# A four-layer graph network kernel: the counted loops over edge groups are written out

## The chip, the cores and the metric

The kernel runs on one core of a Trainium2 chip, as one launch. The metric is the device time in microseconds (us) of that launch. Before the change it was 6823.67 us, the median of 3 runs (6816.05 to 6825.52).

The core's engines run at the same time and meet only through semaphores: TensorE (PE; its weight loads are listed as PEld), VectorE (DVE), ScalarE (ACT), GpSimd (POOL) and SyncE (SP). Each engine has a sequencer, written with a q behind the name (DVEq). It executes register, branch and wait instructions itself and hands the others to the engine.

## The reference, cut to what matters

6250 nodes with 128 features and 100000 edges sorted by destination go through four graph layers, each followed by a residual add and a layer norm:

```python
x = layernorm(x + L0(x, edge_attr_128, edge_weight, src, dst))  # product over a node's edges
x = layernorm(x + L1(x, edge_attr_20, edge_weight, src, dst))   # sum over edges into the src node
x = layernorm(x + L2(x, edge_index))                            # softmax over a node's edges
x = layernorm(x + L3(x, edge_attr_128, src, dst))               # the same, with mish and edge features
```

L0 multiplies, for each edge, the gathered source row, the edge features and a filter of the edge weight (two matmuls with softplus), and multiplies these up per destination. L1 makes a filter from 20 edge attributes and sums edges scattered by index. L2 and L3 compute four attention logits for an edge, a softmax over the edges of a destination, and the weighted sum of edge rows.

## The kernel before, in words

The edges are padded to 100352 and cut into NG = 98 groups of GE = 1024 edges, 8 tiles of 128 (GT = 8). Seven stages loop over the groups:

- `setup` counts the edges of each node from one-hots (L227 on VectorE, L345 on GpSimd).
- `filter_products` (layer 0): GpSimd gathers the source rows, 8 indirect DMAs a group (`gather_group`, L431). ScalarE computes exponentials and softplus, TensorE the matmuls and transposes. VectorE does L610, L615, L619, L625, L631, L636, L639 and the scan L644 for each group.
- `filter_sums` (layer 1): 8 indirect DMAs a group that add into four tables (L1140). VectorE writes their indices (L1100, L1102) once earlier scatters have landed.
- `attention_scores` (layer 2): gathers by L431 into as_G_a or as_G_b. VectorE adds the logits (L1289, L1292) once the gathers of the group have landed, and makes the one-hots of a later group with two tensor_scalar instructions (L1297).
- `weighted_sums` (layers 2 and 3): ScalarE builds one-hots (8 times L1602, then L1606), GpSimd weights the rows (L1617), TensorE multiplies (L1589), VectorE adds into the node table (L1640).
- `edge_attention` (layer 3): gathers by L431 into ea_G_a or ea_G_b. VectorE does L1401 once they have landed, then L1407, the one-hots L1412 (two instructions), L1416, L1419, L1422 and L1424.

Between them stand stages that are straight code: `node_stage` after each layer, `scan_masks` and `segment_softmax`.

Every buffer of a group exists twice, for even groups (names ending in _a, slot 0) and for odd ones (_b, slot 1). The order of work on an engine is that of its `step(s)` function: one step handles, for example, group s on one line and group s - 2 on another (`s.ago(2)`), which makes a software pipeline. Each instruction waits for counts on semaphores that follow from the group's number, and columns and DRAM rows are addressed with `bass.ds(t.n * GE, GE)`.

`over_groups(eng, body, lag)` runs the steps, in each engine's own program. The first 2 * PAIRS0 = 6 and the last `lag` are written out by Python, with constant numbers. The steps between are a counted loop of two steps a turn, 46 turns, in which `pair` is a register: wait values and addresses with it are computed by register instructions on the sequencer. `wait_pos` (L94) issues a wait and leaves it out where the count is a constant of 0 or less. In the loop the semaphore counts go on rising, so there is no barrier and no reset between turns.

The gathers of `filter_sums` and `attention_scores` for the node tables are waited for in `wait_ranked`: for a constant group number by one semaphore, inside the loop by the last two of six.

Of the kernel before, what the change touches and what calls it, by code (L numbers as in the profile page):

```python
# [29 lines left out]
NG = -(-E // GE)  # L30
# [22 lines left out]
PAIRS0 = 3  # L53
# [25 lines left out]

def over_groups(eng, body, lag):  # L80

    for i in range(2 * PAIRS0):
        body(Step(i // 2, i % 2))
    with eng.Fori(PAIRS0, NG // 2) as pair:
        body(Step(pair, 0))
        body(Step(pair, 1))
    for i in range(NG, NG + lag):
        body(Step(i // 2, i % 2))


# [52 lines left out]
def setup(nc, g, d):  # L143

    half = NT // 2
    with ExitStack() as c:
# [27 lines left out]
        with nc.Block() as block:  # L174
            @block.vector
            def _(eng):
# [44 lines left out]
                def one_hots(step):  # L221
                    t = step.ago(0)
                    if t is None:
# [3 lines left out]
                    eng.tensor_tensor(olo[:, t.slot], bcast(iota_b[:, :], 1, GT), bcast(lo[:, cols], 2, P),  # L227
                                      ALU.is_equal).then_inc(hot, 1)
                over_groups(eng, one_hots, 0)


# [30 lines left out]
            def _(eng):  # L262
# [32 lines left out]
                eng.wait_ge(consts, 8)  # L295
                eng.matmul(C[0:NB, 0:P], zero_b[:, 0:NB], zero_b[:, :], start=True, stop=False, skip_group_check=True)
                over_groups(eng, count, 0)

                eng.wait_ge(vec, at["totals"])
# [9 lines left out]
            @block.scalar  # L309
            def _(eng):  # L310

                eng.wait_ge(vec, at["ramp"])
                eng.activation(ta[:, :], tb[:, :], ACT.Sin, bias=half_pi[:, 0:1], scale=-float(np.pi)).then_inc(cut_sin, 1)
                eng.preload_act_table_set("natural_log_exp_and_others")

                eng.wait_ge(rel_t, 1)
                eng.copy(relc[:, :, :], A[0:SEGC, 0:SEGN * P].rearrange("t (k p) -> t k p", p=P)).then_inc(rel_sb, 1)
                eng.copy(keepc[:, :, :], g.psD[0:SEGC, 0:SEGN * P].rearrange("t (k p) -> t k p", p=P)).then_inc(rel_sb, 1)


                def one_hots(step):
                    t = step.ago(0)
                    eng.wait_ge(off_ok, t.n + 1)
                    wait_pos(eng, hot_hi, 2 * t.n)
                    eng.activation(off2[:, :, :], off[:, t.slot], ACT.Square).then_inc(hot_hi, 1)
                    eng.wait_ge(hot_hi, 2 * t.n + 1)
                    wait_pos(eng, counted, t.n - 1)
                    eng.activation(ohi[:, t.slot], off2[:, :, :], ACT.Relu, bias=1.0, scale=-1.0).then_inc(hot_hi, 1)
                over_groups(eng, one_hots, 0)
# [1412 lines left out]
```

## Time and profile before

| | |
|---|---|
| median of 3 runs | 6823.67 us (6816.05 to 6825.52) |
| the profiled execution | 6827.43 us |
| its span, first to last instruction | 6825.7 us |
| instructions | 92793 |
| PE / PEld busy | 4168.5 us (61%) / 3393.6 us (50%) |
| DVE busy | 3912.9 us (57%) |
| ACT busy | 3003.9 us (44%) |
| POOL busy | 4449.3 us (65%) |
| setup, and filter_products | 0.8 to 289.8 us, and 311.1 to 1437.5 us |
| filter_sums | 1623.4 to 3168.9 us |
| attention_scores, and weighted_sums of layer 2 | 3394.5 to 4459.1 us, and 4606.7 to 4982.7 us |
| edge_attention, and weighted_sums of layer 3 | 5144.9 to 6208.4 us, and 6347.6 to 6723.6 us |

Busy time is the time in which an engine itself executes; what its sequencer does is not in it. No engine is busy throughout, since the stages load them differently. A row of the order of time gives the start, the duration, the instruction by its line, and in brackets the idle time of the engine before it with what ended that. Where several instructions of one kind follow each other they are one row (x2), with the time of all.

### The profile page before, as it was taken

To read this page: it belongs to the slowest core of one execution; us is meant where nothing else is said; L and a number is where in the kernel's file an instruction comes from. 1 tells how busy PE (TensorE), PEld (TensorE's weight loads), DVE (VectorE), ACT (ScalarE), POOL (GpSimd) and SP (SyncE) were. 2 spreads that over 40 slices of the span, in tenths; PEclk is the share of its full clock that TensorE was granted. 3 is DMA by queue.
4 is the path that set the end of the run, shared out by engine and by line. 5 is a ranking of instruction groups with operands and counts; after the bars stand their busy time and mean duration, and the time that the engine had idled before them with its cause. 6 is when DMAs were issued, how large, how long until landed. Compare 5 with 4: busy or idle time off the path is not lost. (4 is left out here: it accounts for less than half of the span.)

```text
span 6825.7 us, 92793 instructions
## 1 busy us (share of the span) xinstructions
PE 4168.5 (61%) x22399; PEld 3393.6 (50%) x22400; DVE 3912.9 (57%) x6492; ACT 3003.9 (44%) x4664; POOL 4449.3 (65%) x3736
## 2 busy tenths in 40 slices
PE   5166666656888888884646666615545666662452
PEld 3133333335666666663546666614535666662452
DVE  9389999964555555553411111155555777777455
ACT  5188888832444444441100000008923555552793
POOL 8567777753888888884077777704537777772355
PEclk5589888866888888886555555559967888886897
DMA  0276667642555555554345555514415555552442
GB/s 9 63 224 217 214 215 217 213 123 72 91 96 91 91 93 94 91 91 74 83 108 128 132 131 130 129 54 138 142 37 149 170 176 173 174 173 66 127 144 68
DMA packets 970772, 855.36 MB, mean 125 GB/s; under 512 B 135880, under 2 KB 822240, under 8 KB 970714
## 3 DMA queue, kind: packets, MB, share of 16 engines
q1 hardware_dynamic: 733370, 592.34, 28.9%
q0 software_dynamic: 197568, 223.52, 18.3%
q10 hardware_dynamic: 39776, 38.80, 1.8%
q8 instruction: 27, 0.44, 0.0%
q14 instruction: 31, 0.25, 0.0%
HBM read 612.60 MB, written 241.73 MB: 125 GB/s over the span
## 5 line engine op out<-in xcount | busy, mean ns | idle before, releaser
L1140 POOL DMA_INDIRECT sums<-fs_total_b,fs_to_b x392 | 625.1, 1595 | 120.0 <-issue 102.1
L1140 POOL DMA_INDIRECT sums<-fs_total_a,fs_to_a x392 | 617.3, 1575 | 119.7 <-issue 93.2
L431 POOL DMA_INDIRECT G_a<-in_x,idx_a x392 | 407.0, 1038 | 193.3 <-issue 129.6
L1617 POOL TENSOR_TENSOR ws_msg_a<-ws_V_a,scores 128x1024 f32<-128x1024 f32 x98 | 187.4, 1912 | 515.4 <-DMA ws_V_a<-rows 321.8
L431 POOL DMA_INDIRECT ea_G_a<-table,ea_idx_a x392 | 411.9, 1051 | 141.0 <-issue 130.2
L431 POOL DMA_INDIRECT G_b<-in_x,idx_b x392 | 414.6, 1058 | 124.1 <-issue 124.1
L1534 ACT COPY sm_stage<-psA 112x896 f32<-112x896 f32 x2 | 1.8, 906 | 1094.0 <-PE psA L1514 1094.0
L1274 PE MATMUL psA<-xe,as_hotT_b 128*128 x1568 | 342.2, 355 | 209.8 <-DVE as_e L1289 209.8
L431 POOL DMA_INDIRECT as_G_a<-table_heads,as_idx_a x392 | 375.3, 958 | 130.5 <-issue 118.9
L431 POOL DMA_INDIRECT ea_G_b<-table,ea_idx_b x392 | 376.8, 961 | 119.4 <-issue 119.4
L431 POOL DMA_INDIRECT as_G_b<-table_heads,as_idx_b x392 | 374.2, 955 | 119.5 <-issue 119.2
L1274 PE MATMUL psA<-xe,as_hotT_a 128*128 x1568 | 342.1, 354 | 175.3 <-DVE as_e L1289 152.6
L1274 PEld LDWEIGHTS psA<-xe,as_hotT_b 128*128 128x128 f32 x1568 | 338.2, 332 | 213.9 <-issue 213.9
L1274 PEld LDWEIGHTS psA<-xe,as_hotT_a 128*128 128x128 f32 x1568 | 338.1, 332 | 179.3 <-issue 179.3
L1100 DVE TENSOR_TENSOR fs_away<-fs_away,fs_first 128x8 f32<-128x8 f32 x98 | 16.4, 167 | 617.1 <-DMA sums<-fs_total_b,fs_to_b 310.5
L1358 PE MATMUL psA<-ea_we,ea_ef_a 128*128 128x128 f32 x784 | 178.8, 420 | 252.5 <-DMA ea_ef_a<-in_ef 252.5
L1589 PE MATMUL psA<-ws_hot_a,ws_msg_a 128*128 128x128 f32 x1568 | 203.9, 284 | 200.4 <-DVE ws_acc_b L1640 152.6
L1358 PEld LDWEIGHTS psA<-ea_we,ea_ef_a 128*128 128x128 f32 x784 | 166.0, 322 | 261.6 <-issue 252.2
L1589 PEld LDWEIGHTS psA<-ws_hot_a,ws_msg_a 128*128 128x128 f32 x1568 | 185.7, 194 | 218.7 <-DVE ws_acc_b L1640 169.4
L1589 PE MATMUL psB<-ws_hot_b,ws_msg_b 128*128 128x128 f32 x1568 | 200.7, 281 | 151.5 <-DVE ws_acc_b L1640 94.8
L1617 POOL TENSOR_TENSOR ws_msg_b<-ws_V_b,scores 128x1024 f32<-128x1024 f32 x98 | 187.4, 1912 | 159.0 <-PE psB L1589 158.7
L1289 DVE TENSOR_TENSOR as_e<-psA,as_G_a 128x32 f32<-128x32 f32 x49 | 9.4, 192 | 464.3 <-DMA as_G_a<-table_heads,as_idx_a 446.9
(411 smaller groups left out, 13069.4 us busy)
## 6 DMA issues: line engine op xcount, KB each, us to landing
ws_V_a<-rows SPq DMA_DIRECT2D x98, 512.0 KB
ws_V_b<-rows SPq DMA_DIRECT2D x98, 512.0 KB
dist_a<-in_ew SPq DMA_DIRECT2D x49, 512.0 KB
dist_b<-in_ew SPq DMA_DIRECT2D x49, 512.0 KB
ef_a<-in_ef SPq DMA_DIRECT2D x49, 512.0 KB
ef_b<-in_ef SPq DMA_DIRECT2D x49, 512.0 KB
rows<-rows_sb_a SPq DMA_DIRECT2D x49, 512.0 KB
rows<-rows_sb_b SPq DMA_DIRECT2D x49, 512.0 KB, 5.7
```

Of the source, the lines that this page charges most:

```text
L431: pool.indirect_dma_start(rows[t.slot][:, k * width:(k + 1) * width], None, table, bass.IndirectOffsetOnAxis(ap=idx[t.slot][:, k:k + 1], a ...
L1100: eng.tensor_tensor(away[:, :], away[:, :], first[:, :], ALU.mult).then_inc(first_ok, 1)
L1140: pool.indirect_dma_start(d["sums"][k % NA], bass.IndirectOffsetOnAxis(ap=to[t.slot][:, k:k + 1], axis=0), total[t.slot][:, P * k:P * k + ...
L1274: ins = eng.matmul(dst_s[:, HEADS * k:HEADS * k + HEADS], hotT[t.slot][:, b, P * k:P * k + P], g.xe[:, :, :].rearrange("p b w -> p (b w)") ...
L1289: eng.tensor_tensor(e[:, :, :], dst_s.rearrange("p (k h) -> p k h", h=HEADS), G[t.slot][:, :].rearrange("p (k w) -> p k w", w=W)[:, :, F:W ...
L1358: ins = eng.matmul(proj[u.slot][:, P * k:P * k + P], ef[u.slot][:, P * k:P * k + P], we[:, :], start=True, stop=True)
L1534: eng.copy(stage[:, h, :, :], seg_ps[h][0:SEGC, 0:SEGN * P].rearrange("t (k p) -> t k p", p=P)).then_inc(stage_ok, 1)
L1589: ins = eng.matmul(win[t.slot][:, P * k:P * k + P], msg[t.slot][:, P * k:P * k + P], hot[t.slot][:, P * k:P * k + P], start=True, stop=True)
L1617: pool.tensor_tensor(msg[t.slot][:, :].rearrange("p (k h f) -> p (k h) f", h=HEADS, f=HD), V[t.slot][:, :].rearrange("p (k h f) -> p (k h) ...
```

## The change

The counted loop is gone: all steps of every edge loop are written out by Python, 98 and the lag, on all engines. Group numbers are then constants everywhere, so that wait values and addresses are constants as well, and `wait_ranked` waits by its constant form. The order of the work, the buffers, the tiles and the arithmetic stay as they are. Registers loaded from a row of ranks at run time (`load_ints`) stay too.

```diff
 def over_groups(eng, body, lag):
 
-    for i in range(2 * PAIRS0):
-        body(Step(i // 2, i % 2))
-    with eng.Fori(PAIRS0, NG // 2) as pair:
-        body(Step(pair, 0))
-        body(Step(pair, 1))
-    for i in range(NG, NG + lag):
+    for i in range(NG + lag):
         body(Step(i // 2, i % 2))
```

## Rows read from the trace of the kernel before

**Rows 1.** Busy time by stretch: products, attention, edge attention (engine busy, clock, DMA share, GB/s)

```profile
311.00:1438.00 1127.00, 678.01 (x2354) 355.74 (x2354) 1037.90 (x791) 936.87 (x882) 821.63 (x784) 0.87 0.70 217
3394.00:4460.00 1066.00, 684.36 (x3136) 676.25 (x3136) 179.98 (x393) 0.00 (x0) 796.05 (x833) 0.50 0.51 125
5144.00:6209.00 1065.00, 697.54 (x4704) 679.13 (x4704) 740.13 (x786) 535.80 (x490) 788.71 (x784) 0.81 0.58 170
```

**Rows 2.** Order of time, VectorE, products: written-out steps, then the counted loop

```profile
387.90 2.35 DVE L644 TENSOR_TENSOR_SCAN run_b<-D,run_a,psD 128x1024 f32<-128x1024 f32 x1
...
398.57 2.35 DVE L644 TENSOR_TENSOR_SCAN run_a<-D,run_b,psD 128x1024 f32<-128x1024 f32 x1
...
899.88 2.35 DVE L644 TENSOR_TENSOR_SCAN run_a<-D,run_b,psD 128x1024 f32<-128x1024 f32 x1
...
903.62 1.22 DVE L615 SCALAR_TENSOR_TENSOR prod<-psB,ef_b 128x1024 f32<-128x1024 f32 x1 [0.21 <-DVE psB L610]
...
921.67 2.35 DVE L644 TENSOR_TENSOR_SCAN run_a<-D,run_b,psD 128x1024 f32<-128x1024 f32 x1
```

**Rows 3.** Line L94, its register instructions on VectorE's sequencer (ns min/median/max, first and last start)

```profile
L94 DVEq ALU_OP  x1978: 40/40/45, 403.7 to 6716.1; - x198
```

**Rows 4.** Order of time, ScalarE, weighted sums of layer 2: written out, then the loop

```profile
4621.44 1.06 ACT L1606 ACTIVATE ws_hot_a<-ws_away 128x1024 f32<-128x1024 f32 x1
...
4625.07 1.06 ACT L1606 ACTIVATE ws_hot_b<-ws_away 128x1024 f32<-128x1024 f32 x1
...
4801.65 1.06 ACT L1606 ACTIVATE ws_hot_b<-ws_away 128x1024 f32<-128x1024 f32 x1
...
4808.98 1.06 ACT L1606 ACTIVATE ws_hot_b<-ws_away 128x1024 f32<-128x1024 f32 x1
```

**Rows 5.** Groups of instructions: half of filter_sums' scatters

```profile
L1140 POOL DMA_INDIRECT sums<-fs_total_b,fs_to_b x392 | 625.1, 1595 | 120.0 <-issue 102.1 <-DMA sums<-fs_total_b,fs_to_b 14.5 <-DMA sums<-fs_total_a,fs_to_a 3.4
```

**Rows 6.** Order of time, VectorE, attention: written out, then the loop

```profile
3477.94 0.19 DVE L1289 TENSOR_TENSOR as_e<-psA,as_G_b 128x32 f32<-128x32 f32 x1 [8.07 <-issue]
...
3478.27 1.41 DVE L1297 TENSOR_SCALAR as_hotT_b<-as_rel_b,iota_col 128x1024 f32<-128x1024 bf16 x2
...
3875.33 0.19 DVE L1289 TENSOR_TENSOR as_e<-psA,as_G_a 128x32 f32<-128x32 f32 x1 [8.00 <-DMA as_G_a<-table_heads,as_idx_a]
...
3875.92 1.47 DVE L1297 TENSOR_SCALAR as_hotT_a<-as_rel_a,iota_col 128x1024 f32<-128x1024 bf16 x2
```

**Rows 7.** Order of time, GpSimd, the gathers beside them

```profile
3477.82 1.32 POOL L431 DMA_INDIRECT as_G_a<-table_heads,as_idx_a  x1 [0.30 <-issue]
...
3875.27 0.94 POOL L431 DMA_INDIRECT as_G_b<-table_heads,as_idx_b  x1 [0.30 <-issue]
```

**Rows 8.** Groups of instructions: edge attention's gathers by slot

```profile
L431 POOL DMA_INDIRECT ea_G_a<-table,ea_idx_a x392 | 411.9, 1051 | 141.0 <-issue 130.2 <-POOLq L429 10.8
...
L431 POOL DMA_INDIRECT ea_G_b<-table,ea_idx_b x392 | 376.8, 961 | 119.4 <-issue 119.4
```

**Rows 9.** Order of time, VectorE, edge attention: one turn of the loop

```profile
5607.97 1.47 DVE L1412 TENSOR_SCALAR ea_hotT_b<-ea_rel_b,iota_col 128x1024 f32<-128x1024 bf16 x2
...
5617.89 1.41 DVE L1412 TENSOR_SCALAR ea_hotT_a<-ea_rel_a,iota_col 128x1024 f32<-128x1024 bf16 x2
```

**Rows 10.** Order of time, GpSimd, the same turn

```profile
5602.98 0.94 POOL L431 DMA_INDIRECT ea_G_a<-table,ea_idx_a  x1 [0.30 <-issue]
...
5607.98 0.94 POOL L431 DMA_INDIRECT ea_G_b<-table,ea_idx_b  x1 [0.30 <-issue]
...
5613.05 0.94 POOL L431 DMA_INDIRECT ea_G_b<-table,ea_idx_b  x1 [0.30 <-issue]
...
5618.05 1.41 POOL L431 DMA_INDIRECT ea_G_a<-table,ea_idx_a  x1 [0.30 <-issue]
5619.76 1.49 POOL L431 DMA_INDIRECT ea_G_a<-table,ea_idx_a  x1 [0.30 <-issue]
```

**Rows 11.** DMA queues: one of those that bring instructions (packets, MB, share of 16 engines)

```profile
q8 instruction: 27, 0.44, 0.0%
```

## The prediction

> **What bounds the kernel now.** I read the busy time by stage first, then the order of time on one engine inside each stage, once in the six steps that are written out already and once in the middle of the counted loop. The first six steps of every stage are the changed code in small, so both forms stand in one trace.
>
> The stages have different limits [rows 1]. In the products stage (311 to 1438 us) VectorE is busy 1037.9 of 1127 us. In the attention stage (3394 to 4460) VectorE is busy 180 us and GpSimd 796, yet GpSimd is the limit: each gather takes 0.94 us and the next starts 0.30 us later [rows 7], 1.25 us for each of 784. The edge-attention stage (5144 to 6209) is the same with 789 us. In filter_sums GpSimd's scatters are the limit: 120.0 us idle before 392 of them is the same 0.30 us each, with no other wait [rows 5]. In the two weighted-sums stages ScalarE goes back to back [rows 4]. So a saving counts on VectorE in one stage, on ScalarE in two, and in the other three only if GpSimd gets through sooner.
>
> **What goes away.** In each of the seven loops every engine executes 46 turns of add, compare and branch, and one register instruction for most waits whose value was computed. One such instruction is 40 ns on VectorE's sequencer [rows 3]. Sequencers run ahead of their engines, so the 40 ns shows only behind a wait that is late.
>
> *Products.* Written out, one group takes 398.57 - 387.90 = 10.67 us between scans; in the loop two take 921.67 - 899.88 = 21.79 us, 10.895 each [rows 2]. Most of it is one place: behind L610 the wait value of L615 is computed, and VectorE idles 0.21 us there in the loop. The gain is 0.225 x 92 groups = 20.7 us. What is late next? GpSimd needs 8 x 1.25 = 10.0 us for a group's gathers, below 10.67. Bounds: 0, if another engine took over at 10.9, and 21.
>
> *Weighted sums.* Written out, ScalarE's period is 4625.07 - 4621.44 = 3.63 us; in the loop two groups take 4808.98 - 4801.65 = 7.33 [rows 4]. (7.33 - 7.26) x 46 = 3.2 us, twice: 6.4 us. Nothing else is near: GpSimd and TensorE wait in this stage. Bounds 0 and 7.
>
> *Setup loop, filter_sums.* In setup VectorE and GpSimd go in lockstep at the same period in both forms: 0. In filter_sums the chain on VectorE that each scatter releases ends in a plain wait in both forms; I take 0. Its scatters average 1595 ns [rows 5]. If its blocking (below) rose by what a blocked gather costs in the attention stage, 0.38 us, in every third group, that is 12 us more; if it fell as far, 12 less.
>
> *Instruction fetch.* 98 copies of a body instead of 8 must be streamed in. The trace of before has 27 blocks of 0.44 MB in all for one queue [rows 11], at stage starts, and no idle time of a limiting engine stands at one. Each limiting engine gets through a few dozen instructions in 10 us, so I take 0. Not shown before is a stream of blocks through a whole stage; 27 x 98 / 8 = 330 blocks, with the shortest gap on GpSimd, 0.30 us, at half of them, give an upper bound of 50 us.
>
> **What gets worse.** GpSimd's indirect DMA is stretched when VectorE runs certain instructions over it, so VectorE's timing relative to GpSimd matters where GpSimd is the limit, though VectorE itself has slack.
>
> *Attention.* When a group's gathers have landed, VectorE runs L1289, L1292 and then L1297 twice (one-hots), while GpSimd is already in the next group but one. From L1289 to L1297 it takes 3478.27 - 3477.94 = 0.33 us written out and 3875.92 - 3875.33 = 0.59 in the loop, three register instructions lying between [rows 6]. Written out, L1297 starts 3478.27 - 3477.82 = 0.45 us into a gather, and that gather takes 1.32 us instead of 0.94. In the loop it starts 3875.92 - 3875.27 = 0.65 us into one, which takes 0.94 [rows 6, 7]. The changed code has the 0.33 everywhere: 0.65 - 0.26 = 0.39, or up to 0.48 in the other slot and with the spread of the landings. That is on the blocked side. I take 0.38 us in 85 of 100 of the 92 groups: +30 us. GpSimd has no idle time to swallow it. Bounds 0 and 92 x 0.38 = 35.
>
> *Edge attention.* Here the trace shows both cases side by side: gathers into ea_G_a average 1051 ns, those into ea_G_b 961 [rows 8], 8 x 0.090 = 0.72 us a group. The one-hots (L1412) of the loop's first half start 5607.97 - 5602.98 = 4.99 us after the last gather whose landing released VectorE, those of the second half 5617.89 - 5613.05 = 4.84 [rows 9, 10]. The second half's meet a gather that starts 0.16 us after them, and it and the next take 1.41 and 1.49 us. The first half's meet one that starts 0.01 us after them, and it takes 0.94. The 0.15 us between the halves are register instructions that the first half executes after its wait, and the second before its own. Written out, neither has them, so both halves come out at 4.84, and the a-slot's cost comes to the b-slot: 0.72 x 46 = +33 us. Bounds: -33, if both fell on the free side, and 46 x (0.47 + 0.55) = +47.
>
> The Trainium skill (SBUF — State Buffer, "Who interferes with whom") says that GpSimd has no SBUF port pair of its own but shares VectorE's second one, that an instruction like tensor_scalar in a 2-port mode takes it whole, and that whoever comes second is blocked outright, descriptor generation included. By that rule the trace agrees: L1297 and L1412 are such instructions, and a blocked gather runs on to just behind one of them. It is the rule that speaks against this change.
>
> **The sum.** 6827.4 (the profiled execution) - 20.7 - 6.4 + 30 + 33 = 6863.3 us. That execution lies 3.8 us above the median of the runs shown, so I expect a median of 6860 us, 0.5% slower.
>
> **Rivals.**
> - *The gain alone:* VectorE's new timing misses the gathers, because landings shift too. 6823.7 - 27 = 6797. For it: the landings spread enough that some written-out groups go free. Against: the early steps of both stages show the blocked case in written-out code. Chance 0.17.
> - *One stage only is blocked:* 6797 + 30 = 6827, or 6797 + 33 = 6830. The margins are 0.05 to 0.1 us in each stage, and the two share only the assumption on landings. Chance 0.22.
> - *The stream of instructions stalls the limiting engine:* +50 us on top, near 6910, slower still. Against: the same code in the written-out steps has no gap. The Trainium skill (Runtime: NRT & Kernel Launch, "Instruction fetch mechanics") says that fetch is sequential and mostly hidden, that a taken branch to a block not held waits for a fetch, and that full unrolling is therefore preferred; by it this rival is unlikely and the loops could be dear. The trace has no fetches inside loops, so nothing is won there. Chance 0.05.
> - *The branches cost more than the rows of one group show, or both slots of edge attention go free:* 6797 - 33 = 6764, chance 0.05.
> - *It doesn't do what it says:* registers stay in the code, the time stays at 6824, chance 0.01.
>
> **Numbers.** Both stages blocked: 0.5, own range 6838 to 6878. The range to hold 8 in 10 takes in the gain alone and leaves out stalled fetches and the far gain: 6795 to 6880. About 0.2% is what a measurement of this kernel can tell from no change: faster (below 6810) 0.21; within, 0.22 (one stage blocked, and the low end of both); slower (above 6837) 0.57.
>
> **What would show it.** No COMPARE_BRANCH on any engine. The products stage's scans 10.67 us apart, and ScalarE 3.63 us in the weighted sums. In the attention stage gathers of some 1.3 us once in each group, and groups of 10.4 to 10.5 us. In edge attention equal means for ea_G_a and ea_G_b, near 1050 ns. If both means are near 960, or the gathers of the attention stage stay at 0.94, the time falls, and my forecast is wrong in its sign. Gaps over 0.30 us between gathers at new places would tell of fetches.

## The result, and the profile after

The changed kernel takes 6867.39 us (median of 4 runs, 6849.11 to 6873.54), the kernel before 6822.75 us (6816.05 to 6825.52, 4 runs, taken with it): a ratio of 1.0062, 95% interval 1.0041 to 1.0084. It is slower by 0.6%. The forecast was 6860 us with a range of 6795 to 6880.

The profiled execution of the changed kernel took 6849.11 us, the shortest of the four, with a span of 6847.1 us. So its stages show less of the loss than the median has; the runs of part 1 below fill this in. The instructions fell from 92793 to 76835. The 1564 COMPARE_BRANCH of the counted loops are gone; the 18 that are left are those of other lines, which the kernel before has too. Every line after L84 has a number lower by 5 than before; in the runs below the numbers are shifted by their own edits.

What was gained is where it was expected. VectorE in the products stage and ScalarE in the weighted sums, in order of time (start, duration, instruction), in the middle of what was the loop:

```profile
880.26 2.35 DVE L639 TENSOR_TENSOR_SCAN run_b<-D,run_a,psD 128x1024 f32<-128x1024 f32 x1
890.94 2.35 DVE L639 TENSOR_TENSOR_SCAN run_a<-D,run_b,psD 128x1024 f32<-128x1024 f32 x1
901.62 2.35 DVE L639 TENSOR_TENSOR_SCAN run_b<-D,run_a,psD 128x1024 f32<-128x1024 f32 x1
```

```profile
4806.66 1.06 ACT L1601 ACTIVATE ws_hot_a<-ws_away 128x1024 f32<-128x1024 f32 x1
4810.29 1.06 ACT L1601 ACTIVATE ws_hot_b<-ws_away 128x1024 f32<-128x1024 f32 x1
4813.92 1.06 ACT L1601 ACTIVATE ws_hot_a<-ws_away 128x1024 f32<-128x1024 f32 x1
```

The scans stand 10.68 us apart (10.895 in the loop [rows 2]), ScalarE's period is 3.63 us (3.665 [rows 4]).

What was lost is in GpSimd's indirect DMAs. The groups of instructions, with busy time and mean duration in ns behind the first bar:

```profile
L1135 POOL DMA_INDIRECT sums<-fs_total_b,fs_to_b x392 | 628.0, 1602 | 121.0 <-issue 108.6
L1135 POOL DMA_INDIRECT sums<-fs_total_a,fs_to_a x392 | 627.4, 1600 | 120.7 <-issue 104.0
...
L426 POOL DMA_INDIRECT ea_G_a<-table,ea_idx_a x392 | 405.4, 1034 | 141.3 <-issue 129.5
...
L426 POOL DMA_INDIRECT ea_G_b<-table,ea_idx_b x392 | 400.6, 1022 | 119.5 <-issue 119.2
```

In edge attention the gathers of the b slot went from 961 to 1022 ns, and those of the a slot from 1051 to 1034 [rows 8]: both slots are now alike. The scatters of filter_sums went from 1595 to 1602 ns in the b slot [rows 5] and from 1575 to 1600 in the a slot. The idle time in front of all of them is the same as before within 2 us a stage, so nothing waits longer; the DMAs themselves got longer. Summed over the 784 gathers of a stage, the time over the free 0.944 us each went from 9.5 to 25.5 us in attention and from 48.6 to 65.9 us in edge attention. The differences, 16.0 and 17.3 us, are what these stages lost.

One group of attention and two of edge attention, as [rows 6, 7] and [rows 9, 10] show them for before; VectorE first, then GpSimd:

```profile
4012.85 0.19 DVE L1284 TENSOR_TENSOR as_e<-psA,as_G_b 128x32 f32<-128x32 f32 x1 [8.70 <-issue]
...
4013.18 1.41 DVE L1292 TENSOR_SCALAR as_hotT_b<-as_rel_b,iota_col 128x1024 f32<-128x1024 bf16 x2
...
5740.96 1.41 DVE L1407 TENSOR_SCALAR ea_hotT_a<-ea_rel_a,iota_col 128x1024 f32<-128x1024 bf16 x2
5742.29 1.22 DVE L1411 SCALAR_TENSOR_TENSOR ea_Y<-ea_rr_b,ea_X_b 128x1024 f32<-128x1024 f32 x1
...
5751.99 1.41 DVE L1407 TENSOR_SCALAR ea_hotT_b<-ea_rel_b,iota_col 128x1024 f32<-128x1024 bf16 x2
```

```profile
4012.76 1.28 POOL L426 DMA_INDIRECT as_G_a<-table_heads,as_idx_a  x1 [0.30 <-issue]
4014.35 1.05 POOL L426 DMA_INDIRECT as_G_a<-table_heads,as_idx_a  x1 [0.30 <-issue]
...
5741.09 1.43 POOL L426 DMA_INDIRECT ea_G_a<-table,ea_idx_a  x1 [0.30 <-issue]
5742.83 1.49 POOL L426 DMA_INDIRECT ea_G_a<-table,ea_idx_a  x1 [0.30 <-issue]
...
5752.12 1.43 POOL L426 DMA_INDIRECT ea_G_b<-table,ea_idx_b  x1 [0.30 <-issue]
5753.86 1.49 POOL L426 DMA_INDIRECT ea_G_b<-table,ea_idx_b  x1 [0.30 <-issue]
```

In attention the one-hots start 4013.18 - 4012.85 = 0.33 us after the add (0.59 in the loop) and 0.42 us into a gather, which takes 1.28 us instead of 0.94. In edge attention the one-hots of both slots meet a gather that starts 0.13 us after them, and it and the next are stretched in both. The next one, 1.49 us, is not under the one-hots any more: it starts at 5742.83, while L1411 runs until 5743.51.

### The profile page after: what moved, and what is told of

Read it like the earlier page. It is cut to its first block and busy times, and to the rows that moved or that the text cites. A ratio compares the mean times of both kernels' runs of the same rounds, so it can differ in the third digit from the quotient of the medians.

```text
span 6847.1 us, 76835 instructions
## 1 busy us (share of the span) xinstructions
PE 4175.8 (61%) x22399; PEld 3405.9 (50%) x22399; DVE 3895.7 (57%) x6491; ACT 3001.6 (44%) x4664; POOL 4475.9 (65%) x3736
## 5 line engine op out<-in xcount | busy, mean ns | idle before, releaser
L1135 POOL DMA_INDIRECT sums<-fs_total_b,fs_to_b x392 | 628.0, 1602 | 121.0 <-issue 108.6
L426 POOL DMA_INDIRECT ea_G_a<-table,ea_idx_a x392 | 405.4, 1034 | 141.3 <-issue 129.5
L426 POOL DMA_INDIRECT ea_G_b<-table,ea_idx_b x392 | 400.6, 1022 | 119.5 <-issue 119.2
L1353 PE MATMUL psB<-ea_we,ea_ef_b 128*128 128x128 f32 x784 | 167.0, 399 | 177.8 <-DMA ea_ef_b<-in_ef 177.8
L1353 PE MATMUL psA<-ea_we,ea_ef_a 128*128 128x128 f32 x784 | 152.5, 374 | 191.3 <-DMA ea_ef_a<-in_ef 191.3
```

Source lines behind the costliest of these rows:

```text
L426: pool.indirect_dma_start(rows[t.slot][:, k * width:(k + 1) * width], None, table, bass.IndirectOffsetOnAxis(ap=idx[t.slot][:, k:k + 1], a ...
L1135: pool.indirect_dma_start(d["sums"][k % NA], bass.IndirectOffsetOnAxis(ap=to[t.slot][:, k:k + 1], axis=0), total[t.slot][:, P * k:P * k + ...
L1353: ins = eng.matmul(proj[u.slot][:, P * k:P * k + P], ef[u.slot][:, P * k:P * k + P], we[:, :], start=True, stop=True)
```

## The experiments

The table has the time of each kernel and the length of four stages in its profiled run: products from the first scan to the end of the last (L644 of before), filter_sums from the first scatter to the end of the last (L1140), attention and edge attention from the first gather to the end of the last (L431). The span is that of the profiled run. Intervals of the ratio to the kernel before are 95%.

| kernel | median us | ratio | products | filter_sums | attention | edge att. | span |
|---|---|---|---|---|---|---|---|
| before | 6822.75 | | 1058.2 | 1481.8 | 999.2 | 1038.3 | 6825.7 |
| changed | 6867.39 | 1.0041-1.0084 | 1038.7 | 1496.7 | 1015.2 | 1055.6 | 6847.1 |
| e1_fp_ws | 6795.25 | 0.9948-0.9976 | 1037.7 | 1480.2 | 1000.5 | 1035.1 | 6793.4 |
| e2_fs_as_ea | 6892.24 | 1.0089-1.0120 | 1057.5 | 1499.3 | 1019.9 | 1069.2 | 6891.5 |
| e3_dve_looped | 6800.39 | 0.9956-0.9980 | 1039.0 | 1482.9 | 999.7 | 1034.7 | 6801.8 |
| e4_dve_flat | 6899.48 | 1.0096-1.0127 | 1057.3 | 1491.6 | 1022.3 | 1069.0 | 6899.4 |
| c4_pad_end | 6868.82 | 1.0049-1.0082 | 1039.3 | 1500.0 | 1018.8 | 1064.6 | 6867.9 |
| d2_pad | 6828.43 | 1.0001-1.0020 | 1041.5 | 1495.6 | 998.9 | 1046.1 | 6825.4 |
| d4_pad | 6820.71 | 0.9989-1.0008 | 1040.8 | 1491.7 | 998.0 | 1052.0 | 6829.0 |
| d8_pad | 6785.23 | 0.9926-0.9959 | 1038.7 | 1488.6 | 1001.0 | 1010.5 | 6782.0 |
| f2_pads | 6792.43 | 0.9935-0.9965 | 1038.0 | 1495.4 | 1001.5 | 1011.9 | 6786.2 |
| f3_split | 6797.00 | 0.9940-0.9971 | 1038.1 | 1485.4 | 998.2 | 1036.5 | 6799.8 |
| f1_best | 6774.35 | 0.9908-0.9935 | 1038.3 | 1482.0 | 1001.1 | 1005.4 | 6775.4 |

### Part 1: which stages, and which engine

The counted loop and the written-out form can be chosen for each stage and each engine alone, since an engine's program counts only its own steps:

```diff
-def over_groups(eng, body, lag):
+def over_groups(eng, body, lag, flat=False):
+    if flat:
+        for i in range(NG + lag):
+            body(Step(i // 2, i % 2))
+        return
     for i in range(2 * PAIRS0):
...
-                over_groups(eng, step, 3)
+                over_groups(eng, step, 3, True)
```

**e1_fp_ws and e2_fs_as_ea** start from the kernel before. The last line is applied for all engines in products and weighted sums in the one, and in filter_sums, attention and edge attention in the other.

> Products and the two weighted-sums stages are written out, the setup loop, filter_sums, attention and edge attention keep the counted loop, on all engines. Theory A (the gains sit in products and weighted sums, the losses in the three stages in which GpSimd is the limit): 20 + 6.5 us below before, about 6796 us, with scans 10.68 us apart and ScalarE's period at 3.63 us. Rival B (streaming in written-out code costs time wherever it stands): products and weighted sums have about half of all written-out instructions, so half of the loss of some 70 us comes back here, and the time is near 6825 to 6830.

> The complement: only filter_sums, attention and edge attention are written out, everything else keeps the loop. Theory A: before plus what the changed kernel lost in these stages, 48 us in its profiled run and about 70 us in its median: 6870 to 6893 us. Rival B: half of the loss, 6850 to 6860. If the two parts don't add up to the whole change (-27 and +70), something outside the stages is shared.

Measured: 6795.25 us, 27.9 below the 6823.15 us of the kernel before taken with it, and 6892.24 us, 69.1 above. Both are where theory A has them, and rival B falls. The two parts add up to +41.2 us; the whole change measured +44.6. So the change is a gain of 28 us and a loss of some 70 us, each bound to its stages. The three stages of the loss are longer by 17.5 + 20.7 + 30.9 = 69.1 us in e2 and by 14.9 + 16.0 + 17.3 = 48.2 us in the profiled run of the changed kernel, whose time also lies 18 us below the median of its runs.

**e3_dve_looped and e4_dve_flat** split the loss by engine: everything written out but VectorE in the three stages, and VectorE alone written out in them.

> Everything written out, but VectorE alone keeps its counted loop in filter_sums, attention and edge attention. Theory A says that the loss is VectorE's timing against GpSimd's indirect DMAs, and that timing is made by register instructions on VectorE's own sequencer: the loss goes, 6796 to 6803 us, gathers of attention back to a mean of 0.957 us and those of edge attention to 1.05 and 0.96 us by slot. Rival B (written-out GpSimd, SyncE or TensorE programs cost the time, by instruction fetch or by earlier transfers): nothing changes, 6850 to 6870.

> The kernel before, but VectorE alone is written out in filter_sums, attention and edge attention, the other engines keep the loop there. Theory A: the whole loss of these stages and no gain, 6870 to 6893 us, as in the kernel that has these stages written out on all engines. Rival B: like before, 6820 to 6830.

Measured: 6800.39 us, in its range, and 6899.48 us, 6 above it. The loss goes with VectorE's program alone, though VectorE is the limit in none of these stages. The gathers of edge attention in e3 and in e4:

```profile
L434 POOL DMA_INDIRECT ea_G_a<-table,ea_idx_a x392 | 405.7, 1035 | 141.1 <-issue 129.8 <-POOLq L432 10.7 <-DMA ea_idx_b<-in_srcG 0.6
...
L434 POOL DMA_INDIRECT ea_G_b<-table,ea_idx_b x392 | 379.1, 967 | 119.5 <-issue 119.2 <-DMA ea_idx_a<-in_srcG 0.3
```

```profile
L434 POOL DMA_INDIRECT ea_G_b<-table,ea_idx_b x392 | 410.2, 1046 | 119.5 <-issue 119.5
...
L434 POOL DMA_INDIRECT ea_G_a<-table,ea_idx_a x392 | 409.5, 1045 | 140.7 <-issue 129.9 <-POOLq L432 10.8
```

With the loop's register instructions on VectorE one slot is blocked (1035) and the other nearly free (967); without them both are blocked alike (1045 and 1046). GpSimd's own program is the written-out one in e3 and the looped one in e4, and makes no difference. In e4 some 10 us more passed between the last scatter and attention's first gather (296.4 against 286.0 us); that stretch is straight code in both kernels. In the other eleven kernels of the table it takes 283.9 to 292.6 us, so it varies, and this stays unexplained.

### Part 2: the moment alone

Nothing so far tells the moment of the one-hots from the register instructions as such. So the changed kernel got tiny memsets before the one-hots of the three stages, to put them off without a register (shown for attention; the lines that declare `lag_pad` and `lag_ok` are left out):

```diff
                     if (t := s.ago(1)) is not None:
                         eng.wait_ge(rel_in[t.slot], 16 * (t.pair + 1))
                         wait_pos(eng, ed_ok, t.n - 1)
+                        wait_pos(eng, lag_ok, t.n)
+                        for i in range(4):
+                            ins = eng.memset(lag_pad[:, i:i + 1], 0.0)
+                        ins.then_inc(lag_ok, 1)
                         for b, place in enumerate((g.iota_col, g.iota_col2)):
```

> The changed kernel with two tiny memsets (59 ns each) on VectorE directly before each pair of one-hots in filter_sums, attention and edge attention, so that these start 0.12 us later and nothing else changes. Theory A (only the moment matters at which the one-hots meet GpSimd's indirect DMA): in attention they move from 0.46 to 0.58 us into the gather, on the free side; in edge attention from 1.10 to 1.22, the free side as well; in filter_sums from 1.48 to 1.60 us behind L1095, free or half free. So 30 to 75 us below the changed kernel's 6867 us: 6790 to 6835. Rival C (register-free code is slower in itself, through earlier transfers or instruction fetch, and the one-hots have nothing to do with it): 6867 us or a little more.

> Four memsets, 0.24 us. Theory A: attention 0.70 us into the gather, free as in the counted loop (0.65 there), stage at 999 us; edge attention 1.34, that is 0.09 us behind the next gather's start, which no trace shows, near the free 1.25: 1000 to 1040 us; filter_sums free or half free, 1470 to 1485. In all 6770 to 6825. Rival C: 6867 or more.

> Eight memsets, 0.47 us. Theory A: the effect is not monotonic, since the gathers come every 1.25 us. Attention 0.93 us into the gather, close to the blocked 1.03 of edge attention: half blocked, 1000 to 1025 us; edge attention 0.3 us into the next gather, below the 0.46 that is blocked in attention: half or fully blocked, 1040 to 1075. So less is won than with the best of the smaller ones: 6810 to 6880. A theory by which VectorE merely has to be later would have it as good as or better than four.

> Control: the changed kernel with the same four memsets in attention and edge attention, but at the end of VectorE's step, where it is idle for microseconds and no one-hot moves. Both theories: as the changed kernel, 6860 to 6875. If it were faster, the memsets themselves and not the moment of the one-hots did it.

Measured: 6828.43, 6820.71, 6785.23 and, with four memsets in attention and edge attention where they move nothing, 6868.82 us against the changed kernel's 6867.39. (The kernel before, taken with these runs, was at 6821.95 us, 0.8 below its median in the result.) The memsets themselves do nothing; where they move the one-hots, up to 82 us go. So rival C falls.

The sizes were not as expected, since a memset moves what follows by less than its 59 ns. One group of attention in d4, VectorE and GpSimd:

```profile
3913.90 0.19 DVE L1290 TENSOR_TENSOR as_e<-psA,as_G_a 128x32 f32<-128x32 f32 x1 [8.07 <-issue]
3914.13 0.19 DVE L1293 SCALAR_TENSOR_TENSOR scores<-as_e 128x32 f32<-128x32 f32 x1
3914.27 0.15 DVE L1299 MEMSET as_lag_pad<- 128x1 f32 x4
3914.36 1.55 DVE L1302 TENSOR_SCALAR as_hotT_a<-as_rel_a,iota_col 128x1024 f32<-128x1024 bf16 x2
```

```profile
3913.79 0.94 POOL L426 DMA_INDIRECT as_G_b<-table_heads,as_idx_b  x1 [0.30 <-issue]
3915.04 1.02 POOL L426 DMA_INDIRECT as_G_b<-table_heads,as_idx_b  x1 [0.30 <-issue]
```

Four memsets take 0.15 us and move the one-hots from 0.33 to 3914.36 - 3913.90 = 0.46 us behind the add, 0.57 us into the gather, which takes its free 0.94. In attention 2, 4 and 8 memsets moved them by 0.06, 0.12 and 0.23 us (medians), and the stage was free with each: 998.9, 998.0 and 1001.0 us. In edge attention they start beside the end of L1402, and the one-hots moved by 0.02, 0.03 and 0.12 us only. It takes 0.06 us to reach the free side there (from 1.10 to 1.16 us into the gather), so d2 and d4 won little (1046.1 and 1052.0) and d8 nearly all (1010.5). d2 and d4 fell into their ranges all the same, but with edge attention above what I gave d4 (1000 to 1040), and filter_sums too (1491.7 against 1470 to 1485). d8 is 25 us below its range, and that it would be worse than d4 was wrong: I had taken shifts two to four times too large. By the measured shifts theory A holds in attention and edge attention.

With the groups of twelve kernels in hand (all of the table but f3) the map can be drawn. For each pair of one-hots: how far into a gather it starts, and by how much the gathers that it runs over exceed 0.944 us each in sum (the same gather and the next two in attention, the next three in edge attention, where L1411 runs on behind the one-hots). Medians:

```
attention        0.35-0.40  0.40-0.45  0.50-0.70  0.75-0.80  0.85-0.90  1.00-1.05
  extra us          0.42       0.46       0.08       0.14       0.25       0.41
edge attention   0.00-0.05  0.10-0.15  0.30-0.35  0.55-0.60  1.00-1.05  1.10-1.15  1.20-1.25
  extra us          0.08       0.16       0.35       0.63       0.96       1.05       0.08
filter_sums      1.00-1.10  1.10-1.17  1.19-1.30  1.30-1.40  1.40-1.50  1.50-1.60
  extra us          0.51       0.57       0.05       0.12       0.19       0.27
```

The last two lines are the same for filter_sums: how far into a scatter the one-hots start, and by how much it and the next exceed the free 1.553 us.

It is a sawtooth: the cost grows with the time that the gather has already run, and falls to 0.08 us at one sharp edge: between 0.46 and 0.48 us in attention, at 1.16 in edge attention, and at 1.18 in filter_sums, where it falls to 0.05. In attention the kernel before sat on the free side (median 0.66 us); the change moved it by 0.2 us, to 0.47, astride the edge. In edge attention one slot sat on the free side (1.20) and the other on the dear one (1.11); the change put both at 1.10, next to the dearest place. In filter_sums 22 of 93 groups started their one-hots 1.00 to 1.18 us into a scatter before, and 40 after; 41 in e4, whose VectorE alone is written out.

### Part 3: length, and a version put together

**f3_split** is the changed kernel; it leaves the moment and cuts the instruction, in all three stages:

```diff
-                            eng.tensor_scalar(hotT[t.slot][:, b, :], rel[t.slot][:, :], place[:, 0:1], None, ALU.is_equal).then_inc(hotT_ok, 1)
+                            for q in range(0, GE, 128):
+                                ins = eng.tensor_scalar(hotT[t.slot][:, b, q:q + 128], rel[t.slot][:, q:q + 128], place[:, 0:1], None,
+                                                        ALU.is_equal)
+                            ins.then_inc(hotT_ok, 1)
```

> The changed kernel with each one-hot instruction of 1024 columns cut into eight of 128, in the same place. Theory A: what blocks a gather is one long instruction over its sensitive part, and it goes on at the next gap; eight short ones hold it for some 0.1 us at most, wherever they fall: attention 1000 us, edge attention 990 to 1015 us, though the one-hots take longer in all, near 2 us, on VectorE's slack. 6790 to 6815 us. A rival D by which the blocked time goes with VectorE's busy time over the gather, not with one instruction's length: longer than now, 6870 to 6900.

Measured: 6797.00 us. Attention is free (998.2 us) and filter_sums gets 11 us back (1485.4), as theory A has it; rival D falls, since the sixteen pieces take 3.2 us instead of 1.4 and hold less. Edge attention missed its range (1036.5 instead of 990 to 1015). VectorE and GpSimd there:

```profile
5430.40 1.22 DVE L1420 SCALAR_TENSOR_TENSOR ea_Y<-ea_rr_b,ea_X_b 128x1024 f32<-128x1024 f32 x1
5431.66 1.23 DVE L1423 TENSOR_TENSOR ea_Y<-ea_Y,ea_aw 128x1024 f32<-128x1024 f32 x1
...
5600.37 3.23 DVE L1414 TENSOR_SCALAR ea_hotT_a<-ea_rel_a,iota_col 128x128 f32<-128x128 bf16 x16
5603.52 1.21 DVE L1420 SCALAR_TENSOR_TENSOR ea_Y<-ea_rr_b,ea_X_b 128x1024 f32<-128x1024 f32 x1
5604.77 1.23 DVE L1423 TENSOR_TENSOR ea_Y<-ea_Y,ea_aw 128x1024 f32<-128x1024 f32 x1
```

```profile
5430.62 1.81 POOL L426 DMA_INDIRECT ea_G_a<-table,ea_idx_a  x1 [0.30 <-issue]
...
5600.54 0.94 POOL L426 DMA_INDIRECT ea_G_a<-table,ea_idx_a  x1 [0.30 <-issue]
5601.79 1.05 POOL L426 DMA_INDIRECT ea_G_a<-table,ea_idx_a  x1 [0.30 <-issue]
5603.15 0.95 POOL L426 DMA_INDIRECT ea_G_a<-table,ea_idx_a  x1 [0.30 <-issue]
5604.40 1.15 POOL L426 DMA_INDIRECT ea_G_a<-table,ea_idx_a  x1 [0.30 <-issue]
```

Beside the pieces a gather is held by 0.13 us at most. But L1420, whole and with both tensor inputs in SBUF, holds one by 0.2 us here and by 0.87 in the rows at 5430 us. The longer one-hots have moved it over the gathers, and 48 of the stage's 784 still took 1.2 us or more. I had left it out. It is L1420 and not L1423, which follows it and also reads two tensors in SBUF. In the thirteen kernels 657 gathers start 0.2 us or more before the end of this instruction (L1416 of before), and each ends 0.81 to 0.83 us behind its end, while L1423 already runs; none of the 1235 that start under L1423 (L1419 of before) takes over 0.97 us. What makes the two differ, no run shows. In the changed kernel this instruction is the 1.49 us gather of the first section: 77 gathers of the stage took over 1.45 us, 55 before, and 11.0 of the stage's 17.3 us lie in gathers that start under it.

**f1_best and f2_pads** put the findings together: f1 is written out but for VectorE's loop in filter_sums, and has 8 memsets in attention and 12 in edge attention; f2 is the changed kernel with 8 in attention, 16 in edge attention and 20 in filter_sums.

> A version put together from the runs so far: everything written out, but VectorE keeps its counted loop in filter_sums (1482 us there against 1497), and the one-hots are put off by 8 memsets in attention and 12 in edge attention. In edge attention 2, 4 and 8 memsets moved them by 0.02, 0.04 and 0.12 us only, because the first ones run beside the end of the instruction before them, and the stage took 1046, 1052 and 1011 us. Theory A: 12 move them by some 0.2 us, past the blocked place for nearly all groups: stage 990 to 1010 us, the kernel 6755 to 6775 us, below both. If the time follows the count of memsets in another way than through the one-hots' place in the gather, it may be anything.

> The changed kernel with 8 memsets in attention, 16 in edge attention and 20 in filter_sums. Theory A: edge attention's one-hots come 0.3 to 0.35 us later, that is 0.2 us into the next gather; nothing shows that place, between the free 0.0 and the blocked 0.46 of attention: 990 to 1040 us. In filter_sums the one-hots come some 0.5 us later; if the stage's 15 us are theirs, it changes from 1497 us, to 1475 to 1485 on a free place. The kernel: 6750 to 6815.

Measured: 6774.35 and 6792.43 us, both in range, with filter_sums in f2 outside of its. f1 is the fastest of all: 0.8% below the kernel before (6824.98 us, taken with it) and 93 us below the changed kernel. Edge attention's gathers there, and one pair of one-hots with the gathers beside it:

```profile
L434 POOL DMA_INDIRECT ea_G_a<-table,ea_idx_a x392 | 379.6, 968 | 141.1 <-issue 130.0 <-DMA ea_idx_a<-in_srcG 11.1
L434 POOL DMA_INDIRECT ea_G_b<-table,ea_idx_b x392 | 376.4, 960 | 119.5 <-issue 118.9 <-DMA ea_idx_a<-in_srcG 0.6
```

```profile
5634.96 0.75 DVE L1425 TENSOR_SCALAR ea_hotT_a<-ea_rel_a,iota_col 128x1024 f32<-128x1024 bf16 x1
5635.62 0.74 DVE L1425 TENSOR_SCALAR ea_hotT_a<-ea_rel_a,iota_col 128x1024 f32<-128x1024 bf16 x1
```

```profile
5634.91 0.95 POOL L434 DMA_INDIRECT ea_G_a<-table,ea_idx_a  x1 [0.30 <-issue]
5636.16 1.02 POOL L434 DMA_INDIRECT ea_G_a<-table,ea_idx_a  x1 [0.30 <-issue]
```

The one-hots start 0.05 us into a gather, over the edge of the sawtooth, and cost 0.09 us instead of 1. In f2, 0.12 us into it (median), they cost a little more (1011.9 us). The 20 memsets in filter_sums brought nothing (1495.4 instead of the 1475 to 1485 expected). By the map they passed the edge and went too far: a median of 1.44 us into a scatter, where a group costs 0.19 us. The two scatters at the one-hots were held by 20.9 us in all, against 26.1 in the changed kernel and 16.9 in the one before, and all other scatters by 17.4, against 11.7 and 8.0. In d8 it was 11.2 and 20.4, in f3 1.2 and 28.0. So what comes behind the one-hots in VectorE's step seems to hold scatters too when it is put off; which instruction does, was not tried. Only the loop on VectorE (1482.0) and the cut instructions bring most of the stage back.

## Why the prediction was right, and where its sizes were off

*The limits of the stages, and where time can be lost without any wait:* right. The idle time between the gathers is unchanged (249.7 us in attention before, 249.6 after), and VectorE, idle for 83% of the one and 30% of the other, decided two stages (e4: +23.1 us in attention, +30.7 in edge attention, by VectorE's program alone).

*Products, -20.7:* measured -19.5 in the changed kernel, -20.5 in e1. *Weighted sums, -6.4:* -2.7 and -3.8 us in the two stages of the changed kernel (379.9 to 377.2 and 379.8 to 376.0, first GpSimd product to last add). The gain of e1, -27.9 us, is the sum of the two terms, 27.1, within its interval.

*Setup, 0:* right, 176.3 us between its first and last one-hots in both.

*filter_sums, 0:* the step that failed. It rested on the chain that each scatter releases ending in a plain wait in both forms, and looked at the scatter's release, not at the one-hots that follow on VectorE. Between L1102 and the one-hots (L1065) the loop had register instructions too: from L1100 to the one-hots it takes mostly 1.47 to 1.48 us after the change and 1.53 to 1.55 before. That moved 18 more groups over the edge at 1.18 us. The two scatters at the one-hots were held by 26.1 us in all instead of 16.9; of the other 5.7 us, 3.7 are other scatters held longer and 2.0 idle time. The stage lost 14.9 us, just beyond the bound of 12 that I had given for just this, by 95 scatters of over 1.65 us instead of 57. VectorE's program alone costs 9.8 (e4), and cutting the one-hots gets 11 back (f3).

*Attention, +30:* the mechanism and the price of one blocked gather were right (0.46 against 0.08 us in the map, 0.38), the share of groups was too high. I took 85 of 100. In the profiles 49 (changed), 61 (e2) and 66 (e4) gathers of the 98 groups took 1.2 us or more (3 before), since the one-hots fall 0.40 to 0.50 us into the gather and the edge is at 0.47. The rows shown of the written-out steps, at 0.45, were already close to it. Measured: +16.0, +20.7 and +23.1.

*Edge attention, +33:* right in e2 (+30.9) and e4 (+30.7); +17.3 in the changed kernel's profiled run, and why that run has less stays open (below). The prediction took the one-hots for the whole cost; the second stretched gather, the 1.49 us one of [rows 10], is L1416's.

*Instruction fetch, 0 with an upper bound of 50:* right in that the gathers' idle time didn't grow, but it may not be without effect (below).

The forecast's 6860 us is 7 us below the measured median. That it is so near owes something to luck, to two errors against each other: filter_sums, 15 too low, and attention, 7 to 14 too high. Against the profiled run alone, for which the sum was 6863.3 us, it is 14 us too high, with edge attention another 16 too high. No semaphore joins VectorE's one-hots to GpSimd's DMAs here, so the sentence above that the engines meet only through semaphores holds for the order of the work, but not for its time.

The Trainium skill (SBUF — State Buffer, "Who interferes with whom") was right in that an instruction like tensor_scalar stops descriptor generation: a blocked gather of attention ends 0.12 us behind the end of a one-hot instruction. It doesn't say that this hangs on the moment, as the map shows. It takes tensor_tensor for harmless to descriptor generation, by inference, and L1423's gathers of at most 0.97 us agree; that the scalar_tensor_tensor L1420 holds a gather until its end, it doesn't say, and its rule that an instruction with two SBUF inputs contends with GpSimd's reads of SBUF doesn't tell the two apart. Its preference for full unrolling (Runtime: NRT & Kernel Launch, "Instruction fetch mechanics") holds here in the stages limited by VectorE or ScalarE, where the loop's register instructions and not its fetches were the cost, and fails in the others.

## What to carry to other kernels

Where GpSimd's indirect DMAs are the limit, ask of every change to VectorE's program where its long tensor_scalar and scalar_tensor_tensor instructions will fall in the gather's period, even if VectorE is idle for four fifths of the time: less than 0.1 us of delay was worth 0.4 to 1 us a group. Write out a loop where the engine that carries it sets the pace; elsewhere try a delay of a few tens of ns, or shorter instructions, and look where the rest of the step lands: in filter_sums a longer delay gave back elsewhere what it won. A kernel whose step sits beside such an edge gains or loses by any small edit, so a term of that kind needs the distribution of places, not one row.

## What was not expected of the hardware

*Written-out programs seem to delay the landing of gathers.* In edge attention, L1396 starts some 2.6 us after the issue of the last gather it needs. In the changed kernel 15 groups were later, up to 4.7 us:

```profile
5249.93 0.94 POOL L426 DMA_INDIRECT ea_G_a<-table,ea_idx_a  x1 [0.30 <-issue]
...
5254.64 1.23 DVE L1396 TENSOR_TENSOR ea_att_a<-psA,ea_G_a 128x1024 f32<-128x1024 f32 x1 [5.55 <-DMA ea_G_a<-table,ea_idx_a]
```

The DMA queues between 5250.8 and 5254.7 us have one block of instructions, and over the stage 44 (4 in the kernel before):

```profile
q8 instruction: 1, 0.02, 1.6%
...
q8 instruction: 44, 0.72, 0.3%
```

Each such block is 16 KB and took 0.9 to 1.4 us. All 15 late groups, and all 9 of e3, have one nearby: 21 of the 24 from 0.4 to 1.6 us behind the start of the last gather, two at 2.5 and 2.6 and one 0.1 before it. The groups on time in these two that have one nearby have it at 0.1 us or earlier, or at 2.1 or later. In e2 7 of 8 late groups have one at 0.8 to 2.0 us, and one group on time has it at 1.9. With VectorE alone written out (e4) there are 4 blocks and 2 late groups. That the block delays the landing is inferred from this alone. GpSimd doesn't wait for these landings, so nothing is lost directly; but a late group's one-hots fall on another place of the sawtooth. In the changed kernel they cost 0.48 us on average with the late groups and 0.71 with the others, so 15 late groups save 3 to 4 us of the 13.6 by which the stage is shorter than e2's; the rest is open. The runs of the changed kernel scatter over 24 us where those of before scatter over 9; whether this has to do with it wasn't tried.

*A memset of one column* took 59 ns and put off what followed by 0.03 us in attention and by 0.01 to 0.015 us behind L1402 (2, 4 and 8 of them).

*The sharp edge:* 0.02 us in the start of VectorE's one-hots, from 0.46 to 0.48 us into a gather, changes it from 1.33 to 0.94 us. Why the sensitive moment of a gather of 0.94 us lies there, no run shows.
